# Inverse roots of the normalizations in a vision-transformer tower: from a power on GpSimd to a logarithm and an exponential on ScalarE

**Trace summary.** How to read it: one execution, slowest core, us unless ns; L and a number is a source line. 1 busy time by engine, 2 the same in 40 slices (tenths; PEclk the granted TensorE clock), 3 DMA queues, 4 the chain that set the end, 5 groups by cost and what they waited for, 6 DMA issues and landing times. The chain is left out here.

```text
span 889.4 us, 16595 instructions
## 1 busy us (share of the span) xinstructions
PE 778.8 (88%) x6298; PEld 562.8 (63%) x6298; DVE 515.6 (58%) x1623; ACT 362.3 (41%) x1001; POOL 209.0 (23%) x249
## 2 busy tenths in 40 slices
PE   4588987988989989889889889889789899999996
PEld 3346746757747756757657656666557796666664
DVE  1256576585685685675675675666563545444442
ACT  1314515515515425425325335334325245555553
POOL 2001322322222222213213124124122011222222
PEclk8588999998998999999989999989998989999999
DMA  9990000001000010000010000020037153223210
GB/s 370 340 289 1 1 2 2 2 12 35 1 12 1 1 45 2 2 12 2 1 45 2 1 12 2 1 83 2 1 134 293 83 168 42 39 44 47 46 25 1
DMA packets 23903, 49.01 MB, mean 55 GB/s; under 512 B 3676, under 2 KB 20352, under 8 KB 22288
## 3 DMA queue, kind: packets, MB, share of 16 engines
q1 hardware_dynamic: 17584, 41.23, 13.2%
q0 software_dynamic: 6096, 5.14, 4.0%
q10 hardware_dynamic: 144, 1.57, 0.5%
HBM read 31.97 MB, written 16.87 MB: 55 GB/s over the span
## 5 line engine op out<-in xcount | busy, mean ns | idle before, releaser
L488 PE MATMUL ps<-arena,xT 128*119 128x256 f32 (+3 forms) x240 | 73.8, 435 | 25.1 <-DVE xT L1219 16.1
L1553 PE MATMUL ps<-arena,xsT 128*128 x192 | 90.3, 592 | 0.0
L1050 POOL TENSOR_TENSOR rstd<-ve,roots 119x1 f32<-119x1 f32 (+1 forms) x60 | 34.8, 580 | 227.2 <-DVE ve L1138 227.0
L605 PE MATMUL ps<-arena,xT 128*119 128x512 f32 (+1 forms) x160 | 77.5, 610 | 0.0
L851 ACT ACTIVATE xT<-ps 128x238 f32<-128x238 f32 x70 | 25.9, 370 | 103.5 <-PE ps L472 103.2
L488 PEld LDWEIGHTS ps<-arena,xT 128*119 128x119 f32 (+1 forms) x240 | 41.0, 192 | 40.1 <-DVE xT L1219 20.2
L1690 POOL DMA_INDIRECT out_dram<-y,row_no x24 | 37.3, 1555 | 102.3 <-ACT y L1653 97.8
L888 ACT ACTIVATE area<-ps,mxh 119x119 f32<-119x119 f32 x160 | 43.2, 376 | 34.3 <-DVE mxh L1211 34.3
L1211 DVE TENSOR_REDUCE mxh<-ps 119x4 f32<-119x476 f32 (+1 forms) x80 | 45.5, 603 | 12.1 <-PE ps L559 11.8
L888 ACT ACTIVATE arena<-ps,mxh 119x119 f32<-119x119 f32 (+1 forms) x160 | 39.9, 351 | 27.6 <-DVE mxh L1211 27.6
L1553 PEld LDWEIGHTS ps<-arena,xsT 128*128 128x128 f32 x192 | 34.6, 190 | 24.2 <-issue 22.9
(11 more groups left out here) (321 smaller groups left out, 1753.2 us busy)
## 6 DMA issues: line engine op xcount, KB each, us to landing
arena<-in_experts SPq DMA_DIRECT2D x8, 1536.0 KB, 9.9
expert_rows<-blank_row SPq DMA_DIRECT2D x8, 1170.0 KB, 13.3
arena<-in_l SPq DMA_DIRECT2D x1, 3882.0 KB, 26.7
arena<-in_patches SPq DMA_DIRECT2D x10, 357.0 KB, 3.7
xs<-expert_rows SPq DMA_DIRECT2D x24, 130.0 KB, 2.1
arena<-in_l SPq DMA_DIRECT2D x1, 2789.0 KB, 12.1
arena<-in_l0f SPq DMA_DIRECT2D x1, 2700.0 KB, 18.0
arena<-in_experts ACTq DMA_DIRECT2D x1, 1536.0 KB, 7.6
```

The lines of the kernel that those rows point to most:

```text
L488: last = mm(PS[u][:tk, bank, 0:n], xT[u][:, (at + c) * TOK:(at + c) * TOK + tk], w[:, c * n:(c + 1) * n], start=(c == 0), stop=(c == KC - 1))
L605: last = mm(PS[u][:tk, 1 + j % 3, :], xT[u][:, c * TOK:c * TOK + tk], C["w_exp0"][:, c * NE0 * E + j * 512:c * NE0 * E + (j + 1) * 512], s ...
L1050: G.tensor_tensor(rstd[u][:tk, :], ve[u][:tk, :], roots[:tk, 0:1], ALU.pow).then_inc(rstd_ready[half], 1)
L1553: last = mm(PS[u][:, 1 + p, :], xsT[u][:, c * 128:(c + 1) * 128], view(arena[:], e_at + (p * KC + c) * FF, [1, FF]), start=(c == 0), stop= ...
```

**Timings so far.**

| | before |
|---|---|
| median of 3 runs | 891.84 us (889.46 to 892.65) |
| the profiled execution: its time, its span | 891.15 us, 889.4 us |
| TensorE matmul busy | 778.8 us (88%) |
| VectorE busy | 515.6 us (58%), 1623 instructions |
| ScalarE busy | 362.3 us (41%), 1001 instructions |
| GpSimd busy | 209.0 us (23%), 249 instructions |
| GpSimd, power of the inverse root (line 1050) | 60 times, 34.8 us, mean 580 ns |
| ScalarE, exponentials of one head (line 888) | 160 times into one buffer, mean 376 ns |
| 45 to 710 us (the groups): TensorE busy | 584.1 us of 665 us |
| 120 to 300 us: ScalarE busy | 74.0 us of 180 us |
| granted TensorE clock, mean | 0.945 |

**Reference program.**

```python
def _layernorm(x, axis=-1, eps=1e-05):
    m = jnp.mean(x, axis=axis, keepdims=True)
    v = jnp.var(x, axis=axis, keepdims=True)
    return (x - m) / jnp.sqrt(v + eps)

def _layer_norm(x, w, b):                      # inside _L0_ffn_ref
    mu = jnp.mean(x, axis=-1, keepdims=True)
    var = jnp.mean(jnp.square(x - mu), axis=-1, keepdims=True)
    return (x - mu) * jax.lax.rsqrt(var + LN_EPS) * w + b
...
h = h + _L0_attn_ref(_layernorm(h, axis=-1), ...)   # 16 heads
h = h + _L0_ffn_ref(_layernorm(h, axis=-1), ...)    # rotary attention, _layer_norm, 8 experts, _layer_norm
h = h + _L1_attn_ref(_layernorm(h, axis=-1), ...)   # gated linear attention over 4 memories
h = h + _L1_ffn_ref(_layernorm(h, axis=-1), ...)    # 8 routed experts and a shared one
```

**Patch.** The inverse root is computed on ScalarE, as exp(-0.5 * ln(var + eps)), in two dependent instructions on one element per partition. GpSimd's power for these six roots is gone (the power on `mse`, line 1104, stays), and so is VectorE's addition of eps, which is now the bias of the logarithm. All numbers in `PLACES` are new (the list of each stage on each engine; ScalarE's lists have one place more for each root, GpSimd's one less), so the woven order of the blocks changes on all four engines.

```diff
 PLACES = {
...
     "act": {
-        "begin_first": (111.9, 191.1),
+        "begin_first": (35.7, 103.7, 165.2),
...
     "pool": {
...
-        "front": (-423.4, -365.6, -217, -8.4, 83, 197),
+        "front": (-471.2, -176.9),
...
-        roots = sb("roots", [128, 4])
+        roots, eps = sb("roots", [128, 4]), sb("eps", [128, 1])
...
+            act.wait_ge(pool_ready, 3)
...
+            def inverse_root(own, u, tk, half, value):
+
+                act.wait_ge(stats[half], value)
+                own.mark(A(lv[u][:tk, :], mv[u][:tk, 1:2], ACT.Ln, bias=eps[:tk, :]))
+                own.wait()
+                A(rstd[u][:tk, :], lv[u][:tk, :], ACT.Exp, scale=-0.5).then_inc(rstd_ready[half], 1)
...
             def begin(u, i):
+                own = Steps(act, own_b["act"])
+                yield
+                inverse_root(own, u, TOK, "a", nth(i, 0, 1, u))
+                own.end()
...
                     A(rd, rd, ACT.Exp, scale=-1.0).then_inc(rden_copied, 1)
+                    yield
+                    inverse_root(own, u, tk, "f", nth(i, k, ROOTS, u))
...
+                for n in (2, 3):
+                    yield
+                    inverse_root(own, u, tk, "f", nth(i, n, ROOTS, u))
                 own.end()
...
                 copy_turn(u, "b", nth(i, 1, TB, u)).then_inc(turn_copied["b"], 1)
+                yield
+                inverse_root(own, u, tk, "b", nth(i, 0, 1, u))
                 own.end()
...
+            G.memset(eps[:], EPS)
...
-            def inverse_root(u, tk, half, value):
-
-                pool.wait_ge(stats[half], value)
-                G.tensor_tensor(rstd[u][:tk, :], ve[u][:tk, :], roots[:tk, 0:1], ALU.pow).then_inc(rstd_ready[half], 1)
...
                 own.wait()
-                own.mark(V.bn_aggr(mv[u][:tk, :], st[u][:tk, :]))
-                own.wait()
-                TS(ve[u][:tk, :], mv[u][:tk, 1:2], EPS, None, ALU.add).then_inc(stats[half], 1)
+                V.bn_aggr(mv[u][:tk, :], st[u][:tk, :]).then_inc(stats[half], 1)
...
             def weighted_norm(own, u, tk, value, src, dst, w, b):
 
-                own.wait()
+                dve.wait_ge(stats["f"], value)
                 own.mark(STT(src[u][:tk, :], src[u][:tk, :], mv[u][:tk, 0:1], C[w][:tk, :], ALU.subtract, ALU.mult))
```

More of the change, by code:

```diff
@@ L119 @@
     "pe": {
[L120 to L136, removed]
@@ L137 @@
-        "shared": (-121.4, -121.4, -121.4, -54.4, -37.3, -8.1, 9.9, 43.2, 47.9, 54.9, 66.8, 166.7),
+        "begin_first": (134.3, 385.8, 545, 646, 667.5),
+        "front_first": (-437.9, -338.5, -265.1, -254.1, -239.4, -225.9, -218, -188.9, -157, -132.9, -126.6, -10.8, -8.7, 45.5,
+                        61, 64.7, 77.4, 101.9, 157.8, 175.6, 226.9, 312.8, 371.1, 377.5, 384.1, 441.8),
+        "back": (-337.5, -291.5, -288.9, -256.9, -246.5, -182.4, -109.9, -102.6, -81.6, -4.2, -4.2, 8, 8, 11.8, 12.2,
+                 16.5, 37.6, 39.5, 45, 46.8, 53.2, 125.7, 157.7, 165.8, 224.5, 248.5),
@@ new lines @@
+        "begin": (311.1, 480.1, 496.5, 502.1, 550.3),
+        "front": (-551.6, -354.6, -242.1, -195.7, -147, -120.2, -103.5, -15.8, -6.3, 4.9, 14.5, 23.3, 35.4, 127.5,
+                  162.6, 175.1, 214.2, 223.5, 250.5, 251.9, 277.9, 309.6, 327.6, 329.8, 435.6, 451.2),
+        "route": (300.6, 310.5, 360.7),
+        "back_mid": (-272.3, -267.7, -244.2, -231.7, -199.7, -89.9, -73.7, -22.4, -3, 8.6, 69.8, 74, 82.5, 95.2, 118.6,
+                     150.3, 163.4, 164.1, 179.8, 188.8, 190.3, 192.1, 200, 204.2, 232.6, 244.9),
@@ new lines @@
+        "front_last": (-593.5, -512.5, -198.9, -190, -184, -143.8, -73, 32.5, 44.7, 63.1, 73.3, 109.6, 135.3, 207.7, 208.5,
+                       211.8, 215, 219.5, 226.5, 233.7, 279.2, 353.5, 379.5, 487.8, 513.5, 562.4),
+        "route_mid": (324.5, 335.8, 356.5),
+        "back_last": (-197.4, -176.8, -148.1, -145, -145, -119, -111.3, -105, -96.2, -93.6, -79.1, -74.5, -67.2, -43.5,
+                      -35.8, -16.4, -5.1, 4.3, 5.9, 6.2, 21.4, 32, 32.7, 39.7, 45.9, 48.8),
+        "route_last": (56.7, 62.2, 125.8),
@@ L138 @@
+        "shared": (-236.7, -210.1, -143.3, -88.2, -30.9, -2.6, 36.5, 44.7, 45.9, 53.4, 67.5, 234.7),
     },
     "act": {
-        "begin_first": (111.9, 191.1),
[L141 to L157, removed]
+        "begin_first": (35.7, 103.7, 165.2),
+        "front_first": (-483.6, -471.3, -463.9, -443.2, -402.2, -402.2, -344.8, -312.8, -296.4, -265.1, -232.3, -192.1, -191,
+                        -171.1, -121.8, -78.3, -50.8, -42.2, -20, -8.3, 196.6, 235.4),
@@ new lines @@
+        "back": (-312.3, -163.6, -127, -122.8, -122.8, -119.2, -74, -56.7, 46.7, 72.2, 95.6, 102.5, 119.4, 119.9,
+                 120.3, 120.4, 125.4, 150.8, 177.2, 202.9),
+        "begin": (238.1, 291.4, 401.4),
+        "front": (-554.5, -213.9, -176.7, -163.6, -120.8, -101.7, 66.4, 72.2, 115.9, 124.4, 127.5, 127.5, 128, 128.2,
+                  151.2, 172.9, 199.8, 201.3, 210.4, 253.6, 423.6, 457.9),
+        "route": (203, 219.6),
+        "back_mid": (-405.7, -376.2, -368.4, -330.9, -325.3, -298.3, -281.7, -267.8, -195.1, -176.1, -174.4, -173.8,
+                     -130.7, -111.2, -97, -97, -92.6, -74.2, -14.6, 26.6),
@@ new lines @@
+        "front_last": (-416.8, -400.6, -400.6, -382.8, -297, -282, -190.5, -190.5, -188.2, -161.1, -82.3, -82.3, -63.1,
+                       -63.1, -53.2, -49.3, -28.8, -16.9, -7.7, 296.6, 302, 302.1),
+        "route_mid": (92.6, 104.5),
+        "back_last": (-199.4, -175, -145.8, -128.8, -126.3, -123.9, -122.4, -116.2, -89.5, -59, -59, -52.6, -33.8, -33.5,
+                      -14.3, 3.7, 3.7, 4.1, 54.5, 99),
+        "route_last": (99.1, 99.1),
+        "shared": (-188.7, -81.4, -81.2, -7.9, 51.6, 73.2, 73.7, 143.2),
@@ L158 @@
     },
     "pool": {
[L160 to L163, removed]
-        "front": (-423.4, -365.6, -217, -8.4, 83, 197),
-        "route": (69.9,),
-        "back_mid": (-432, -394.1, -380.7, -252.4, -237.4, -232.9, -227.9, -197.3, -108.2, -7.9),
-        "front_last": (-553.5, -419.8, -182.9, -62.1, 109.7, 204.9),
@@ L168 @@
-        "route_mid": (34.9,),
-        "back_last": (-88.9, 4.5, 4.5, 30.5, 48.7, 67.9, 69.6, 69.6, 75.5, 99.5),
-        "route_last": (127.2,),
+        "begin_first": (),
+        "front_first": (-361.3, -299.6),
+        "back": (-566.9, -426.1, -336.7, -245.8, -245.2, -226.9, -145.7, -82.9, -39.2),
+        "begin": (),
+        "front": (-471.2, -176.9),
+        "route": (-39.1,),
+        "back_mid": (-455.4, -438.5, -362.1, -261.4, -254.9, -174.3, -126.8, -87.3, -84.1),
+        "front_last": (-548.8, -127.5),
@@ L171 @@
+        "route_mid": (-35.7,),
+        "back_last": (-105.6, -104, -65.9, 21, 108.7, 117.9, 128.4, 134.1, 154.8),
+        "route_last": (154.9,),
         "shared": (),
@@ L173 @@
     "dve": {
[L174 to L189, removed]
@@ L190 @@
-        "route_last": (170.3, 170.3, 252.3),
-        "shared": (-71.4, -58.6, -35, -20, 23, 25.8, 29.6, 87.4, 105.6, 131.5, 170.2, 357.2),
+        "begin_first": (464.6, 540.2, 797.1, 845.2),
+        "front_first": (-519.8, -496.9, -496.9, -425.8, -276.4, -217.3, -182.4, -158.4, -141.2, -141.2, -141.2, -141.2,
+                        -140.4, -140.4, -140.4, 59.9, 194.3, 209.6, 247.5, 250.6, 323.4, 380.5, 582.9, 710.4, 713.7, 856.1),
+        "back": (-438.4, -310.4, -225.5, -212, -180.4, -129.3, -65.5, -65.5, -15.4, 63.6, 162.5, 195.6, 239.2, 339.7,
+                 384.8, 402.7),
@@ new lines @@
+        "begin": (558.8, 594.9, 720, 730.5),
+        "front": (-474.4, -438.4, -377.5, -245.9, -192.4, -148.3, -103.7, -80.7, -4.3, 49.6, 77, 128.6, 128.6, 170.7,
+                  203.5, 284.3, 352, 369.3, 433.9, 444, 453, 534.2, 575.8, 619.6, 718.1, 849.2),
+        "route": (456.2, 525.9, 610.1),
+        "back_mid": (-424, -415, -414.5, -351.2, -209, -197.7, -165.4, -103.9, -72.1, -57.2, -28.3, -13.8, 158.7, 350.2,
+                     420.6, 488.7),
+        "front_last": (-603.4, -575.3, -541.1, -512.7, -362.1, -267.1, -207.3, -207.3, -119.4, -79.8, -40.3, -14.3, 2.3,
+                       22.8, 57.1, 66.3, 289.2, 300.9, 377.9, 664, 819.4, 894.1, 959.5, 979.1, 1219.9, 1295.4),
@@ L192 @@
+        "route_mid": (618.4, 739.7, 792.9),
+        "back_last": (-230.1, -228, -212.8, -210.4, -200.4, -119.4, -100.7, -49.6, -45.2, -39.3, -11.4, 1.9, 20.4, 45.4,
+                      114.4, 235),
+        "route_last": (235.1, 235.1, 277.8),
+        "shared": (-146.4, -122.4, -50.1, -47, -15.4, 33.2, 65.7, 92.5, 194.2, 209.9, 242.4, 457.2),
     },
@@ L319, in tower_kernel @@
         AbS = two("a_shared", [128, H1 * TOK])
-        st, mv, ve, rstd = two("st", [128, 6]), two("mv", [128, 2]), two("ve", [128, 1]), two("rstd", [128, 1])
+        st, mv, lv, rstd = two("st", [128, 6]), two("mv", [128, 2]), two("log_var", [128, 1]), two("rstd", [128, 1])
         lg, lg4, d8, pr, mx8 = (two(n, [128, 8]) for n in ("lg", "lg4", "d8", "pr", "mx8"))
@@ L1045, in _ @@
             pool.wait_ge(pool_ready, 5)
```

(8 more changed lines are left out.)

**After the run.** Change in run time: -0.73%.

The kernel after takes 883.93 us (median of 6 runs, 882.61 to 886.16) against 890.8 us of the kernel before in the same comparison: a ratio of 0.9927, 95% interval 0.9912 to 0.9942. The profiled execution took 884.46 us, its span is 882.6 us, its mean granted TensorE clock 0.943.

A forecast was written before the change was run, and what follows sets the result against it. The prediction took TensorE, busy 584 of 665 us in the groups, to idle mostly at ends of chains of small steps. 30 roots x 0.3 us = 9 us, less 2 us, leaves 7 us: 885 us, range 874 to 898 us.

The forecast's parts named there:

- Two small ScalarE instructions take 0.54 us, where addition and power took 0.85 us.: Between statistics and normalization: two one-element ScalarE instructions take 0.54 us instead of 0.85 us, saving 0.3 us of delay per root.
- Half of the 60 roots are on the path: 9 us, less 2 us that are filled or blocked.: TensorE's waits in the groups: 30 roots save 0.3 us each, 9 us; other-half work and blocking exponentials take off 2 us.
- A root that waits for its statistics holds back exponentials and copies that TensorE needs: if 20 of 60 cost 1 us each, 903 us.: ScalarE's fixed order: waiting roots block other work, 20 us against 9 us saved, 903 us; slower by over 0.5%: chance 0.22.
- The new order of all blocks can move this either way; no row prices it.: Block order of the whole kernel: could move the time either way; given no size and no chance of its own.

**Why the prediction was right.**

The forecast was 885 us, 7 us faster than the 891.84 us known then; the kernel takes 883.93 us, 6.9 us less than the kernel before in the same comparison (ratio 0.9927, 95% interval 0.9912 to 0.9942). The main cause is the shorter delay between a normalization's statistics and its normalization. Two runs show it from both sides, in the new order of the blocks. With one more 0.2 us instruction put into each of the 60 roots, and everything else as after, the kernel took 890.84 us, the time of the kernel before; the roots came 13.6 us later in sum, and the time rose by 6.9 us. With the power put back on GpSimd and the new order kept on the other engines it took 889.7 us, although ScalarE had 28.5 us less to do. ScalarE's load is not free: an instruction behind each root, where nothing waits for it, brought 886.26 us.

- **"Two small ScalarE instructions take 0.54 us, where addition and power took 0.85 us."** Right: in one chain, from the end of the statistics to the start of the normalization, 0.85 us became 0.60 us, and in the median the root is ready 0.56 us behind the statistics, where it was 0.81 us. The logarithm takes 0.294 us rather than the 0.21 us taken for it; the exponential takes 0.203 us. Each normalization started 0.2 us earlier on average rather than 0.3 us.
- **"Half of the 60 roots are on the path: 9 us, less 2 us that are filled or blocked."** Right in the sum, and partly by luck, for two errors cancel. The prediction took 0.3 us for 60 roots, 18 us, and let 7 us of them through, 39%. The 60 normalizations started 12.0 us earlier in all, a third less than that, and 6.9 us of it came through, 58%. For the roots themselves the share is about the same in both directions: 12.4 us earlier gave 6.9 us, and 13.6 us later cost 6.9 us. The part that the waits show is smaller: TensorE's waits for transposes of normalized rows fell by 4.1 us, its idle time from 45 to 700 us by 4.6 us. Of the gain, 1.2 us lies in the last stage, where no code changed and a stretch of 6.8 us at half clock is gone.
- **"A root that waits for its statistics holds back exponentials and copies that TensorE needs: if 20 of 60 cost 1 us each, 903 us."** It did not happen. All waits of TensorE for ScalarE, from 45 to 705 us, are 25.4 us before and 25.0 us after. Nor did the roots themselves stand behind the exponentials more than before: nine of 60 began over 0.5 us behind their statistics in both kernels, 8.2 and 10.6 us in sum. In the middle of the run ScalarE is busy 82.5 of 180 us instead of 74.0.
- **"The new order of all blocks can move this either way; no row prices it."** The order alone, with the power left on GpSimd, took 889.7 us (ratio 0.9992, 0.9975 to 1.001): nothing. The new root alone, in the old order, took 888.43 us (ratio 0.997, 0.9952 to 0.9989): two fifths of the gain, and with the interval between a seventh and two thirds. The two parts alone come to 0.4%, both together to 0.7%; the difference is little more than its own uncertainty of about 0.3% (the three half-intervals combined). The prediction's sum has no term for it: the root was worth 1.8 us in the order that it found and 5.8 us in the order that was made for it.

What the order adds to the root shows in TensorE's clock and not in its waits, as far as single traces tell. In the old order the new root took more idle time from TensorE (9.1 us of the span) than the kernel after did (7.0 us), but TensorE was busy 788.9 us with the same matmuls, where the kernels before and after have 778.8 and 779.0 us. The granted clock was 0.939 in the median of its ten runs, 0.944 in the six of after, 0.947 for before. That trace is of the slowest of the ten; with one addition on VectorE moved, a trace of the old order with the new root has 784.2 us busy and 100.1 us idle at clock 0.939.

Where the clock fell can be read from the traces, one for each kernel. Between 120 and 600 us it fell 5 times in the kernel before and 8 times in each of the seven other kernels that were traced, the one with the old root in the new order among them. At the start of the last stage it fell, for 6.8 us, in all three kernels of the old order and in none of the five of the new one. From 700 to 720 us (us, busy time of each engine with instructions, granted clock, DMA share, GB/s): before, the new root in the old order, the old root in the new order, and after.

```profile
700.00:720.00 20.00, 16.26 (x93) 14.19 (x94) 11.83 (x50) 4.89 (x11) 3.18 (x4) 0.83 0.29 97
700.00:720.00 20.00, 15.63 (x88) 13.28 (x88) 12.32 (x50) 5.59 (x13) 2.63 (x3) 0.83 0.26 87
700.00:720.00 20.00, 16.24 (x120) 14.57 (x119) 13.84 (x53) 7.01 (x15) 3.17 (x4) 1.00 0.35 118
700.00:720.00 20.00, 17.26 (x134) 16.14 (x135) 12.28 (x48) 7.47 (x15) 2.64 (x3) 1.00 0.42 142
```

So the old order with the new root has both the falls in the middle and the one at the end, and the kernel after only those in the middle. Why the clock fell more often in the middle with every change of root or order stays open.

What a lower mean clock costs differs between kernels. Of the kernel before, 13 runs at 0.943 took a median 891.83 us and 19 at 0.949 took 889.51 us, 0.4 us for each 0.001. Of the kernel after with one VectorE addition moved, three runs at 0.943 took a median 886.82 us and three at 0.949 took 880.65 us, 1.0 us for each 0.001. So 0.939 against 0.947 would be 3 to 8 us, an estimate from these runs.

One candidate for the order's part was tested: an addition on VectorE that stood in front of eight normalizations. Putting it back there in the kernel after gave 883.11 us, no more than after; moving it away in the old order gave 887.22 us instead of 888.43 us. At equal clock the two differences are 2.0 and 1.3 us, so it may carry a part; this is not settled. Which engine's new order matters was not settled either; TensorE's and ScalarE's orders were not exchanged by themselves.

**What to carry to other kernels.**

A few one-element instructions between statistics and normalization are a delay more than a load: judge them by the time from the end of the statistics to the start of the next large instruction, and count the chains that TensorE waits for; here 12 us less delay in sum gave 6.9 us. A tiny operation can be worth moving to the engine that finishes it sooner even if that is the busier one: here each root was ready 0.25 us earlier, which gave about 0.1 us of kernel time for each, and TensorE's waits for the busier engine did not grow. A change of durations and the order of the blocks belong together in a woven kernel: here the root alone gave 0.3%, the order alone nothing measurable, both 0.7%. When idle time falls and the time does not follow, compare TensorE's busy time for the same matmuls; and where the runs of one kernel fall into groups by granted clock, compare runs at the same clock beside the medians.

**What the runs showed of the hardware.**

Two things were not expected. TensorE's clock fell to its lower level, 1.2 GHz, for stretches of 3.4 or 6.8 us in the midst of dense work, and the average over a run differs between orders of the same instructions: a median of 0.944 in the kernel after, 0.939 with the same root in the old order. Around one such stretch in after (columns as above, the granted clock third from the end):

```profile
444.00:451.00 7.00, 6.85 (x26) 3.81 (x24) 5.58 (x28) 1.15 (x6) 0.00 (x0) 1.00 0.00 0
451.00:458.00 7.00, 4.66 (x42) 3.60 (x42) 6.07 (x16) 2.40 (x10) 2.24 (x2) 1.00 0.24 55
458.00:465.00 7.00, 6.45 (x24) 5.27 (x24) 3.60 (x16) 5.23 (x22) 0.00 (x0) 0.52 0.22 85
465.00:472.00 7.00, 6.33 (x100) 5.13 (x101) 4.33 (x10) 4.03 (x10) 2.31 (x3) 1.00 0.01 2
```

In the 7 us ahead of the fall TensorE was busy 4.66 us, in the lower stretch (0.52) 6.45 us, and then the clock was back at 2.4 GHz. The next one, one group later, looks the same:

```profile
516.00:523.00 7.00, 4.80 (x42) 3.51 (x42) 6.11 (x16) 2.55 (x11) 2.14 (x2) 0.99 0.13 36
523.00:530.00 7.00, 6.54 (x25) 5.72 (x26) 3.51 (x17) 4.87 (x21) 0.00 (x0) 0.53 0.01 4
530.00:537.00 7.00, 6.33 (x104) 5.12 (x102) 4.20 (x9) 3.92 (x9) 2.31 (x3) 1.00 0.01 2
```

Each follows a thin part of a group, where TensorE waits for small steps (4.7 and 4.8 of 7 us busy). But not every thin part is followed by a fall. In after, each group has a second one about 20 us earlier, and in the kernel before three groups pass without a fall; one window of each kind, after and before:

```profile
432.00:439.00 7.00, 4.41 (x61) 3.08 (x53) 5.30 (x15) 2.07 (x7) 1.05 (x1) 1.00 0.00 1
326.50:333.50 7.00, 4.13 (x36) 2.83 (x36) 5.99 (x16) 2.54 (x10) 2.19 (x3) 1.00 0.47 139
```

The first is followed by 7 us at full clock with TensorE busy throughout, the second by 5.9 of 7 us busy at full clock (1.00). The Trainium skill, page "TensorE: Matmul & The Clock Gate", section "What's actually happening", says that the throttled clock is the default state and that activity releases it. The falls behind thin parts agree with that; the thin parts without a fall, and the lower average of the new root in the old order, which had less idle time from 45 to 700 us than after (69.5 against 73.4 us) at a lower clock (0.939 against 0.944), are not told by it.

The second is the price of small instructions on ScalarE: the logarithm with its bias in a tile took 0.09 us more than the exponential without one (294 against 203 ns), a third of such a small instruction.
